# Moving the routing of the first part of each expert stage into the mixing stage ahead of it

## The chip, the cores and the metric

One core of a Trainium2 chip. Its engines are TensorE (PE in the profile, its weight loads PEld), VectorE (DVE), ScalarE (ACT), GpSimd (POOL) and SyncE (SP), which only issues transfers. The metric is the device time of one execution in microseconds; the median of three runs counts.

## The reference

Eight layers, each added to its input, over 8 batches of 512 tokens with 128 features. Four are mixing layers, four are expert layers:

```python
x = L0_attn_a_x
x = x + _L0_attn_a_ref(_layernorm(x), ...)   # RWKV: a scan over time
x = x + _L0_ffn_ref(_layernorm(x), ...)      # 8 experts, top 1, hidden 512, gelu
x = x + _L0_attn_b_ref(_layernorm(x), ...)   # attention, 16 heads of 8
x = x + _L0_ffn_ref(_layernorm(x), ...)
x = x + _L1_attn_a_ref(_layernorm(x), ...)   # laplacian attention
x = x + _L1_ffn_ref(_layernorm(x), ...)      # 8 experts, top 2, hidden 256, relu
x = x + _L1_attn_b_ref(_layernorm(x), ...)   # Mamba
x = x + _L1_ffn_ref(_layernorm(x), ...)
```

An expert layer of the first kind takes, for each token, the expert of the largest logit and multiplies its output by that logit's softmax value; the second kind takes the two largest and divides their weights by their sum:

```python
logits = x @ Wr + br
idx = jnp.argmax(logits, axis=-1)
gates = jnp.take_along_axis(jax.nn.softmax(logits, axis=-1), idx[..., None], axis=-1)[..., 0]
for ei in range(e):
    h = jax.nn.gelu(xf @ W1[ei] + b1[ei], approximate=False)
    out = out + (h @ W2[ei] + b2[ei]) * (gf * (idxf == ei))[:, None]
```

## The kernel before

**Stages.** The kernel runs the eight layers as stages (STAGES): rwkv, top1, heads, top1, laplace, top2, mamba, top2. The residual m.x (4096 tokens, 128 x 128 tiles side by side, four tiles a batch) stays in SBUF. Each engine has its own program for each stage, ordered by semaphores; between two stages every engine drains, adds one to s.stage and waits for the four others (between, the records "L1957").

**A mixing stage** runs in rounds: body(new, now, late, done) works on up to four batches at once, each one step further (rounds, or rounds_unrolled for the heads). The last two or three rounds only drain the pipeline, and engines wait for one another in them. In the heads' stage a batch is 16 slots of work, one head each; in Mamba's, 32 steps.

**An expert stage** works on tokens in sorted order. The batches are split in parts (PARTS: 3 and 5 batches for top-1; 2, 3 and 3 for top-2), and each part is routed and sorted by itself. For a part:
- statistics (VectorE, L365 to L374), inverse deviations (GpSimd, L535), normalising to f.xn (VectorE, L379);
- transposes (TensorE, L255) and their copy (ScalarE, L324), logits (TensorE, L270), 4 tiles a batch;
- route: the largest logit, one-hot rows f.hot, exponentials on ScalarE (L339), gates;
- ranks: two matmuls with f.hot (L277, L278); places: where each token goes in the sorted order, f.index (L450), and the owner of each group (L452);
- scatter (GpSimd, L541): one indirect transfer for each 128 rows, so lanes = 4 x batches x top.

The sorted rows are padded so that each group of 128 belongs to one expert: groups = lanes + 7. A chunk is up to four groups. SyncE loads a chunk (L584) once all the scatters of its part have landed, TensorE transposes it one chunk ahead (turn_sorted), and the loop over all groups of the stage follows: VectorE copies the expert's weights to a ring of five slots (fill_slot, L463), four groups ahead; TensorE runs the first layer (L288) and, two groups later, the second (L296); ScalarE the activation (L332); VectorE adds the bias and stores the sum (keep, L475). A top-1 group has 4 x 128 hidden features, a top-2 group 2 x 128.

**The way back.** In a top-1 stage GpSimd sends each group of results to its tokens (send_back, L559), one indirect transfer a group, 46 a stage; SyncE fetches them by batch (L595) and VectorE adds them times the gate (L486). In a top-2 stage SyncE stores chunks and GpSimd gathers, one indirect transfer a lane (L552), 64 a stage. GpSimd's queue in order is: inverse deviations, the scatters of all parts, then the send-backs or gathers. After the first top-1 stage ScalarE clears the heads' stack (heads_fill, L796 and L797) once the last second layer is done.

The order in which VectorE routes before its loop is this:

```python
    for p, part in enumerate(f.parts):
        if p + 1 < len(f.parts):
            statistics(f.parts[p + 1])
        route(p, part)
        places(p, part)
        if p + 1 < len(f.parts):
            normalise_part(p + 1, f.parts[p + 1])
```

so that every part is routed before the first group, the second beside the scatters of the first.

## Time and profile before

| | |
|---|---|
| median of 3 runs | 2233.64 us (2233.52 to 2234.12) |
| profiled execution, its own time | 2230.0 us |
| its span, mean granted clock of TensorE | 2228.0 us, 0.832 |
| busy: TensorE, VectorE, ScalarE, GpSimd | 74%, 75%, 48%, 49% |

The stages in the trace, by the last addition to x of each (us from the span's start):

| stage | ends at | first scatter | first matmul of an expert | last indirect transfer begins |
|---|---|---|---|---|
| RWKV | 158.0 | | | |
| top-1 | 315.7 (ScalarE's fill) | 183.0 | 207.6 | 303.5 |
| heads | 832.2 | | | |
| top-1 | 985.1 | 854.1 | 878.4 | 974.2 |
| Laplace | 1133.4 | | | |
| top-2 | 1332.2 | 1154.6 | 1200.4 | 1326.2 |
| Mamba | 2023.9 | | | |
| top-2 | 2222.1 (output follows) | 2045.1 | 2090.9 | 2217.3 |

A timeline row reads: start us, duration us, engine, line of the kernel, operation, out<-in, shapes, how many are merged, and in brackets the idle time before it and what ended it. A row of groups has, behind the bars, busy us and mean ns of one, then the idle time before them with what ended it. A duration of TensorE for several records is from the first's start to the last's modelled end; the step between two starts is the better measure of rate.

### The profile page before, as it was taken

To read this page: it belongs to the slowest core of one execution; us is meant where nothing else is said; L and a number is where in the kernel's file an instruction comes from. 1 tells how busy PE (TensorE), PEld (TensorE's weight loads), DVE (VectorE), ACT (ScalarE), POOL (GpSimd) and SP (SyncE) were. 2 spreads that over 40 slices of the span, in tenths; PEclk is the share of its full clock that TensorE was granted. 3 is DMA by queue.
4 is the path that set the end of the run, shared out by engine and by line. 5 is a ranking of instruction groups with operands and counts; after the bars stand their busy time and mean duration, and the time that the engine had idled before them with its cause. 6 is when DMAs were issued, how large, how long until landed. Compare 5 with 4: busy or idle time off the path is not lost. (4 is left out here: it accounts for less than half of the span.)

```text
span 2228.0 us, 28443 instructions
## 1 busy us (share of the span) xinstructions
PE 1651.1 (74%) x8402; PEld 976.7 (44%) x8402; DVE 1663.3 (75%) x3348; ACT 1060.0 (48%) x2010; POOL 1089.6 (49%) x875
## 2 busy tenths in 40 slices
PE   5637946999999986965546924887888898884692
PEld 2326931323332326953436922443444444433692
DVE  7986557888888825557766653899999999997664
ACT  4433640666666772638813613534434444431361
POOL 5545751211222005843127761667666666674776
PEclk8756976999999995977756966988997898896696
DMA  8703324333333201330003620000000000000363
GB/s 249 113 3 59 89 61 52 45 45 45 45 42 44 28 2 46 87 116 0 0 13 104 169 68 29 0 1 0 1 1 0 0 1 0 0 0 15 104 168 105
DMA packets 150618, 108.69 MB, mean 49 GB/s; under 512 B 16744, under 2 KB 141936, under 8 KB 150352
## 3 DMA queue, kind: packets, MB, share of 16 engines
q1 hardware_dynamic: 137296, 80.00, 17.9%
q0 software_dynamic: 13184, 27.06, 3.9%
q8 instruction: 60, 0.98, 0.2%
q14 instruction: 78, 0.64, 0.1%
HBM read 42.97 MB, written 44.38 MB: 39 GB/s over the span
## 5 line engine op out<-in xcount | busy, mean ns | idle before, releaser
L1562 POOL TENSOR_TENSOR m_hc<-m_state,bc 128x512 f32<-128x512 f32 x256 | 378.0, 1477 | 215.8 <-DVE m_state L1505 215.8
L974 DVE TENSOR_REDUCE maxima<-banks 128x1 f32<-128x512 f32 x512 | 320.1, 681 | 46.5 <-PE banks L824 45.4
L1432 ACT ACTIVATE banks<-banks,rates 128x512 f32<-128x512 f32 x256 | 168.7, 661 | 341.7 <-PE banks L1278 341.1
L932 ACT ACTIVATE h_p<-banks 128x512 f32<-128x512 f32 x512 | 274.2, 597 | 112.8 <-PE banks L832 111.4
L1505 DVE TENSOR_TENSOR_SCAN m_state<-banks,m_drive 128x512 f32<-128x512 f32 x256 | 309.8, 1211 | 22.1 <-ACT banks L1432 20.4
L332 ACT ACTIVATE hid<-banks,slot 128x128 f32<-128x128 f32 x708 | 211.5, 367 | 122.5 <-PE banks L288 122.2
L824 PE MATMUL banks<-ks,qs 128*128 128x512 bf16 x512 | 204.9, 403 | 41.0 <-DMA qs<-nothing 22.2
L288 PE MATMUL banks<-xt,slot 128*128 128x128 f32 x1416 | 213.1, 287 | 23.0 <-DVE slot L463 15.0
L296 PE MATMUL banks<-slot,hid 128*128 128x128 f32 x1416 | 202.3, 278 | 0.0
L288 PEld LDWEIGHTS banks<-xt,slot 128*128 128x128 f32 x1416 | 185.1, 198 | 32.6 <-issue 28.2
L832 PE MATMUL banks<-qs,ks 128*128 128x512 bf16 x512 | 190.5, 381 | 4.3 <-ACT h_p L932 2.5
L1269 PE MATMUL banks<-high,choose 128*128 128x512 f32 x256 | 148.5, 580 | 57.0 <-DVE m_drive L1499 39.9
L475 DVE TENSOR_TENSOR ys<-banks,slot 128x128 f32<-128x128 f32 x262 | 76.3, 291 | 150.9 <-PE banks L296 149.3
L296 PEld LDWEIGHTS banks<-slot,hid 128*128 128x128 f32 x1416 | 181.3, 194 | 0.0
L1499 DVE TENSOR_TENSOR m_drive<-banks,bc 128x512 f32<-128x512 f32 x256 | 171.3, 669 | 11.2 <-PE banks L1270 11.0
L1027 POOL TENSOR_TENSOR h_less<-less_rest,zero 8x512 bf16<-8x512 f32 x16 | 16.5, 1029 | 326.8 <-DVE less_rest L981 326.8
L1277 PE MATMUL banks<-high,choose 128*128 128x512 f32 x256 | 127.0, 496 | 44.9 <-DVE m_state L1505 44.2
L541 POOL DMA_INDIRECT sorted_x<-xn,index x128 | 127.1, 993 | 55.7 <-issue 38.2
L324 ACT ACTIVATE xt<-banks 128x512 f32<-128x512 f32 (+1 forms) x100 | 58.7, 587 | 199.9 <-PE banks L255 198.7
L552 POOL DMA_INDIRECT yg<-sorted_y,index x128 | 127.2, 994 | 48.6 <-issue 45.7
L824 PEld LDWEIGHTS banks<-ks,qs 128*128 128x128 bf16 x512 | 50.0, 98 | 222.5 <-DVE maxima L974 160.7
L841 PE MATMUL banks<-h_p,h_v 128*32 128x512 f32 x1024 | 136.4, 605 | 5.8 <-ACT h_p L932 5.5
(260 smaller groups left out, 3212.1 us busy)
## 6 DMA issues: line engine op xcount, KB each, us to landing
xg<-sorted_x SPq DMA_DIRECT2D x38, 256.0 KB
sorted_y<-ys SPq DMA_DIRECT2D x38, 256.0 KB
qs<-part SPq DMA_DIRECT2D x144, 64.0 KB
ks<-part SPq DMA_DIRECT2D x144, 64.0 KB
sorted_x<-zeros SPq DMA_DIRECT2D x3, 1984.0 KB, 15.6
xg<-rows SPq DMA_DIRECT2D x20, 258.0 KB
t1w<-in_t1w SPq DMA_DIRECT2D x16, 256.0 KB, 6.1
yg<-home SPq DMA_DIRECT2D x16, 256.0 KB
```

The lines of the kernel that those rows point to most:

```text
L288: last = pe.matmul(m.bank[2 + g % 3][:, n * P:(n + 1) * P], f.slot[:, g % SLOT_RING, n * P:(n + 1) * P], x, start=True, stop=True)
L296: last = pe.matmul(m.bank[5 + g % 3][:, 0:P], f.hid[:, g % 3, n, :], f.slot[:, g % SLOT_RING, (NB + n) * P:(NB + n + 1) * P], start=n == 0 ...
L332: act.activation(f.hid[:, g % 3, n, :], m.bank[2 + g % 3][:, n * P:(n + 1) * P], f.func, bias=bias).then_inc(f.hidden, 1)
L824: pe.matmul(m.bank[bank][:, :], f.qs[:, h, head, tile * P:(tile + 1) * P], f.ks[:, h, head, :], start=True, stop=True).then_inc(f.ring_mad ...
L832: pe.matmul(m.bank[5 + item % SHIFTED_BANKS][:, :], f.ks[:, h, head, tile * P:(tile + 1) * P], f.qs[:, h, head, :], start=True, stop=True) ...
L932: act.activation(f.p[:, slot % 2, j, :], m.bank[5 + item % SHIFTED_BANKS][:, :], ACT.Exp, scale=1.0 / math.sqrt(HD)).then_inc(f.exps, 1)
L974: dve.reduce_max(f.maxima[:, tile, head:head + 1], m.bank[bank][:, :], AX_X).then_inc(f.ring_read, 1)
L1269: pe.matmul(m.bank[4 + n % 2][:, :], chosen, f.high[:, h, 1, half, :], start=True, stop=False)
L1432: act.activation(m.bank[2 + n % 2][:, :], m.bank[2 + n % 2][:, :], ACT.Exp, scale=f.rates[:, col:col + 1]).then_inc(f.decays, 1)
L1499: dve.tensor_tensor(f.drive[:, n % 4, :], m.bank[4 + n % 2][:, :], f.bc[:, b[1] % 2, 0, :], ALU.mult).then_inc(f.driven, 1)
L1505: dve.tensor_tensor_scan(f.state[:, n % 4, :], m.bank[2 + n % 2][:, :], f.drive[:, n % 4, :], 0.0, ALU.mult, ALU.add).then_inc(f.states, 1)
L1562: pool.tensor_tensor(f.hc[:, n % 8, :], f.state[:, n % 4, :], f.bc[:, now[1] % 2, 1, :], ALU.mult).then_inc(f.weighed, 1)
```

## The change

1. **A front.** Part 0 of each expert stage is routed in the last rounds of the mixing stage ahead of it: front_tensor, front_scalar and front_vector are generators that the mixing stage's programs advance (Beside.until) at given rounds or slots. Statistics, normalising, transposes, logits, choosing, gates, ranks and places keep their work; GpSimd's inverse deviations too. Their buffers get memory of their own; transposed tokens go to m.xn.
2. **Scatter at once.** GpSimd counts itself as drained at the mixing stage's end and issues the scatters of part 0 before it waits for the others.
3. **Spread.** The last part is routed inside the loop over groups: at group numbers start + k one batch is normalised (start is 3 for top-1, 2 for top-2), three groups later transposed, then logits, choose, gates, exponentials, and ranks and places at start + n + 6 for n batches: group 13 for top-1, 11 for top-2. The middle part of top-2 is still routed ahead of the loop, now behind the filling of the first four slots.
4. **Parts and banks.** Top-1 parts are 4 and 4 batches: 16 scatters each, and 46 groups as before. All transposes of the expert stage use one PSUM bank, so each waits for the copy of the one before; logits and ranks use bank 1.
5. GpSimd's order in a top-1 stage is now: scatter of part 1, then the send-backs (the scatter of part 0 went ahead). heads_fill waits for the last sum rather than the last second layer. Two masks fewer are made (CONSTANTS), and a gap in the heads' memory goes (HEADS_GAP).

```diff
-PARTS = {1: (3, 5), 2: (2, 3, 3)}
+PARTS = {1: (4, 4), 2: (2, 3, 3)}
...
+SPREAD_FROM = {1: 3, 2: 2}
+class Spread:
+    def __init__(self, part, top):
+        self.part, start, n = part, SPREAD_FROM[top], len(part.batches)
+        self.normalise = {start + k: k for k in range(n)}
+        self.tokens = {start + 3 + k: i for k, i in enumerate(part.batches)}
+        self.logits = {g + 1: i for g, i in self.tokens.items()}
+        self.choose, self.gates, self.exps = start + n + 2, start + n + 3, start + n + 4
+        self.ranks = self.places = start + n + 6
...
+def turn(pe, m, f, i, sources, banks):
+    if i >= 2 or banks[0] == banks[1] and i:
+        pe.wait_ge(f.turn_kept, f.base.turn_kept + i - int(banks[0] != banks[1]))
...
+def front_tensor(pe, m, f, tokens_at, ranks_at):
+    part = f.parts[0]
+    for k, i in enumerate(part.batches):
+        yield tokens_at[k]
+        if i == 0:
+            f.arrive(pe)
+        turn_tokens(pe, m, f, 0, i)
+        if k:
+            logits(pe, m, f, 0, i - 1)
+    yield tokens_at[len(part.batches)]
+    logits(pe, m, f, 0, part.batches[-1])
+    yield ranks_at
+    ranks(pe, m, f, 0)
...
+def front_vector(dve, m, f, at):
+    f.tally = Tally(dve, f.steps, f.base.steps)
+    yield at[0]
+    part_statistics(dve, m, f, f.parts[0])
+    if f.top == 2:
+        part_statistics(dve, m, f, f.parts[1])
+    yield at[1]
+    normalise_part(dve, m, f, 0)
+    yield at[2]
+    f.arrive(dve)
+    choose(dve, m, f, 0)
+    yield at[3]
+    gates(dve, m, f, 0)
+    yield at[4]
+    places(dve, m, f, 0)
...
     for g in range(len(f.groups)):
+        if f.spread:
+            if g in f.spread.normalise:
+                normalise_part(dve, m, f, last, f.spread.normalise[g])
+            if g == f.spread.choose:
+                choose(dve, m, f, last)
+            if g == f.spread.gates:
+                gates(dve, m, f, last)
+            if g == f.spread.places:
+                places(dve, m, f, last)
...
+    if f.early:
+        inverse_deviations(pool, m, f, last)
+        for p in range(1, last + 1):
+            scatter(pool, f, p)
...
     if f.back:
         for g in range(len(f.groups)):
             send_back(g)
...
 def rwkv_tensor(pe, nc, m, s, f, stage):
+    front = Beside(front_tensor(pe, m, f.ahead, (0, 0, 0, 0, 0), 1))
...
+        if now and not new:
+            pe.wait_ge(f.k_kept, BATCHES)
+            front.until(0)
+        if late and not now:
+            front.until(1)
...
 def rwkv_vector(dve, nc, m, s, f, stage):
+    front = Beside(front_vector(dve, m, f.ahead, (0, 2, 3, 3, 3)))
...
         if late:
+            if ending:
+                front.until(2)
             dve.tensor_tensor(f.num[:, :], f.e[:, h, 3, :], v, ALU.mult).then_inc(f.terms, 1)
...
+        if now and not new:
+            front.until(0)
+        if ending:
+            front.until(3)
...
 def rwkv_pool(pool, nc, m, s, f, stage):
+        if late and not now:
+            front_inverses(pool, m, f.ahead)
...
 heads:   front_tensor (4, 5, 6, 7, 8), 11; front_scalar (4, 5, 6, 7), 10; front_vector (0, 2, 9, 11, 11)
 laplace: front_tensor (0, 0, 0), 1;        front_scalar (0, 0), 1;        front_vector (0, 1, 2, 2, 3)
 mamba:   front_tensor (NG+9, NG+9, NG+10), NG+20;                         front_vector (NG, NG+6, NG+20, NG+20, NG+20)
...
-                between(pool, n)
+                if n + 1 < len(stages) and stages[n + 1] in (TOP1, TOP2) and f.ahead.early:
+                    pool.drain().then_inc(s.stage, 1)
+                    f.ahead.arrive(pool)
+                    scatter(pool, f.ahead, 0)
+                    pool.wait_ge(s.stage, 4 * (n + 1))
+                else:
+                    between(pool, n)
```

(The three lines "heads", "laplace" and "mamba" stand for the same edit in those stages' programs, with their turns.)

## Rows read from the trace of the kernel before

**Rows 1.** Groups of instructions, GpSimd, 205 to 304.5 us (busy, mean ns | idle before)

```profile
L559 POOL DMA_INDIRECT home<-ys,home x46 | 53.0, 1153 | 16.9 <-issue 10.7 <-DVE ys L475 6.2
...
L541 POOL DMA_INDIRECT rows<-xn,index x20 | 23.3, 1167 | 13.0 <-DVE index L450 7.2 <-issue 5.2 <-DVE ys L475 0.6
```

**Rows 2.** Timeline of the first top-1 stage, all engines

```profile
167.20 3.17 DVE L379 TENSOR_SCALAR xn<-x,mean,rstd 128x128 f32<-128x128 f32 x12 [2.38 <-POOL rstd L535]
...
183.04 1.20 POOL L541 DMA_INDIRECT rows<-xn,index  x1 [4.16 <-DVE index L450]
...
183.17 5.28 DVE L379 TENSOR_SCALAR xn<-x,mean,rstd 128x128 f32<-128x128 f32 x20
...
197.23 0.96 POOL L541 DMA_INDIRECT rows<-xn,index  x1 [0.31 <-issue]
...
202.48 2.13 PE L255 MATMUL banks<-ident,xg 128*128 128x128 f32 x8 [1.38 <-DMA xg<-rows]
...
205.41 0.96 POOL L541 DMA_INDIRECT rows<-xn,index  x1 [7.22 <-DVE index L450]
...
207.61 0.77 PE L288 MATMUL banks<-xt,slot 128*128 128x128 f32 x2 [3.00 <-DVE slot L463]
...
301.71 7.03 ACT L796 ACTIVATE qs<-zeros 64x8192 f32<-64x8192 f32 x1 [1.54 <-PE banks L296]
...
303.50 0.96 POOL L559 DMA_INDIRECT home<-ys,home  x1 [0.30 <-issue]
```

**Rows 3.** Windows: busy us (instructions) of PE, PEld, DVE, ACT, POOL; granted clock; DMA share; GB/s

```profile
213.00:237.00 24.00, 24.00 (x217) 24.00 (x217) 13.26 (x29) 16.27 (x55) 19.13 (x17) 1.00 0.17 54
...
788.00:831.00 43.00, 37.48 (x220) 10.22 (x216) 4.16 (x14) 36.38 (x70) 2.18 (x2) 1.00 0.01 1
```

**Rows 4.** Timeline inside the first top-1 loop, PE and DVE

```profile
213.12 0.29 DVE L475 TENSOR_TENSOR ys<-banks,slot 128x128 f32<-128x128 f32 x1 [3.19 <-PE banks L296]
...
222.29 0.60 PE L255 MATMUL banks<-ident,xg 128*128 128x128 f32 x4
...
222.72 1.06 PE L288 MATMUL banks<-xt,slot 128*128 128x128 f32 x8
...
235.76 0.29 DVE L475 TENSOR_TENSOR ys<-banks,slot 128x128 f32<-128x128 f32 x1 [0.59 <-PE banks L296]
```

**Rows 5.** Timeline of the last rounds of RWKV

```profile
145.87 1.22 DVE L689 TENSOR_TENSOR_SCAN sum_w<-exps 128x512 f32<-128x512 f32 x1 [1.22 <-ACT exps L666]
...
149.78 1.46 POOL L744 TENSOR_TENSOR rwkv_ew<-exps,sum_wv 128x512 f32<-128x512 f32 x1 [1.16 <-DVE sum_wv L698]
```

**Rows 6.** Timeline of the heads' last round and of the second top-1 stage

```profile
816.35 0.26 DVE L989 RECIPROCAL h_inverse<-banks 128x16 f32<-128x16 f32 x1 [8.92 <-PE banks L855]
...
854.11 1.06 POOL L541 DMA_INDIRECT rows<-xn,index  x1 [4.14 <-DVE index L450]
...
974.19 0.96 POOL L559 DMA_INDIRECT home<-ys,home  x1 [0.30 <-issue]
```

**Rows 7.** Timeline of Laplace's end and the top-2 stage behind it

```profile
1132.69 0.69 DVE L1181 TENSOR_TENSOR x<-banks,x 128x512 f32<-128x512 f32 x1 [4.79 <-PE banks L1133]
...
1144.58 0.23 DVE L402 COPY lg<-banks 128x64 f32<-128x64 f32 x1 [1.17 <-PE banks L270]
...
1154.55 1.06 POOL L541 DMA_INDIRECT sorted_x<-xn,index  x1 [8.79 <-DVE index L450]
...
1154.79 3.38 DVE L379 TENSOR_SCALAR xn<-x,mean,rstd 128x128 f32<-128x128 f32 x12
...
1175.52 0.18 DVE L450 CAST index<-dest 128x24 uint32<-128x24 f32 x1
...
1265.13 0.99 POOL L552 DMA_INDIRECT yg<-sorted_y,index  x1 [4.13 <-issue]
```

**Rows 8.** Timeline of Mamba's end and the last stage's first scatter

```profile
2017.35 0.75 DVE L1512 SCALAR_TENSOR_TENSOR m_y<-m_x,skip,banks 128x512 f32<-128x512 f32 x1 [2.82 <-PE banks L1287]
...
2045.06 1.08 POOL L541 DMA_INDIRECT sorted_x<-xn,index  x1 [8.78 <-DVE index L450]
```

More of the change, by code:

```diff
@@ L749, in body @@
             normalise(pool, nc, m, s, ahead, stage)
+        if late and not now:
+            front_inverses(pool, m, f.ahead)
     rounds(pool, body, 4)
@@ L896, in body @@
                 turn_maxima(now, 0)
+            if former and not now:
+                front.until(slot)
         if former:
@@ L941, in body @@
                 minus_maxima(now, 0)
+            if former and not now:
+                front.until(slot)
         if former:
@@ L1011, in body @@
                 rest_of_maxima(now, 0)
+            if former and not now:
+                front.until(slot)
         if former:
@@ L1033, in body @@
             normalise(pool, nc, m, s, new, stage)
+        if former and not now:
+            front_inverses(pool, m, f.ahead)
         if former:
@@ L1135, in body @@
             last.then_inc(f.out, 1)
+        if now and not new:
+            pe.wait_ge(f.queries, BATCHES)
+            pe.wait_ge(f.values_biased, BATCHES)
+            front.until(0)
+        if late and not now:
+            front.until(1)
     rounds(pe, body, 4)
@@ L1167, in body @@
             act.activation(f.size[:, h, :], f.y[:, h, :], ACT.Abs).then_inc(f.absolutes, 1)
+        if now and not new:
+            front.until(0)
+        if late and not now:
+            front.until(1)
     rounds(act, body, 4)
@@ L1176, in laplace_vector @@
     ahead = Steps(dve, f.ahead_steps, 3)
+    front = Beside(front_vector(dve, m, f.ahead, (0, 1, 2, 2, 3)))
     def body(new, now, late, done):
+        if late and not now:
+            front.until(1)
         if done:
@@ L1363, in body @@
                 result(former, None)
+            if former and not now:
+                front.until(NG + n)
     pe.wait_ge(f.chosen, 1)
@@ L1435, in body @@
                 beside.until(n)
+            if former and not now:
+                front.until(NG + n)
     rounds(act, body)
@@ L1541, in body @@
                 take_statistics(dve, nc, m, s, after(new, 1), stage, steps)
+            if former and not now:
+                front.until(NG + n)
     rounds(dve, body)
@@ new lines, in experts_plan @@
+            for p, part in enumerate(f.parts):
+                part.banks = (0, 0, 1, 1) if f.early else (0, 1, 2 + 2 * p, 3 + 2 * p)
+            if f.early:
+                f.parts[0].banks = FRONT_BANKS[stages[n - 1]]
+            f.spread = Spread(f.parts[-1], top) if f.early else None
+            f.ahead_parts = range(int(f.early), len(f.parts) - int(f.early))
+            f.token_turn, f.chunk_turn = turns(f)
+            f.gate, f.index, f.owner, f.parts[0].deviations, f.parts[0].buffers = fronts[top]
```

480 lines of the change are left out of this document (300 added, 180 removed).

## Prediction, written before the changed kernel was timed

> **What bounds the kernel now.** The page is read first for its slices: no engine is full over the span (VectorE 75%, TensorE 74%), so the time is a sum of eight stages with different limits, and only the stages the change touches matter. Next come the groups of instructions of the first top-1 stage [rows 1]. What the reader is to see there is not a busy share but a queue: GpSimd issues 20 scatters and 46 send-backs, 66 indirect transfers, and its idle time between them is mostly "issue", 0.30 us after each. Then the same stage in order of time [rows 2]. There is a serial front first: normalising starts at 167.20, the first scatter leaves at 183.04, the last of 12 at 197.23, the rows are back and being transposed at 202.48, and the first matmul of an expert is at 207.61. The second part is routed beside the 12 scatters, and its scatters leave at 205.41, before the loop begins. From there GpSimd works almost without pause until its last send-back at 303.50 + 0.96 = 304.5: (304.5 - 205.4) / 66 = 1.50 us each, or 1.45 without the 3.5 us of real pauses. So the GpSimd queue is as long as the loop and ends with it. Third, the windows and the loop's rhythm [rows 3, 4]: TensorE is busy in 24.00 of 24 us at a granted clock of 1.00. A group takes (235.76 - 213.12) / 12 = 1.89 us, and everything put into the loop on TensorE is paid in full. The top-2 stages are a chain on GpSimd too: scatters from 1154.55 to about 1240, then 64 gathers, with one pause of 4.1 us for stores [rows 7].
>
> **The first top-1 stage, with the RWKV stage ahead of it.** The front moves into the last rounds of the RWKV stage. Its statistics of 16 tiles (about 4.5 us; the estimate is from the 12-tile normalising, 3.17 us in rows 2, and the seven small operations at 0.17) stand before the scan that now starts at 145.87, which was waiting 1.2 us; so the scan starts at about 149.2, 3.3 us later. GpSimd's inverse deviations are queued behind its last product (149.78 + 1.46 before, so about 154.6 now) and take some 2.9 us. VectorE normalises right behind its own scans, ahead of the product that starts the batch's last chain, and waits for them: 157.6 [rows 5]. From the start of normalising to the first scatter the rows give 15.8 us for 12 tiles (167.20 to 183.04) and 22.2 for 20 (183.17 to 205.41), so 19.0 for 16: first scatter at 176.7 instead of 183.04. On the way RWKV's last output matmuls wait in TensorE's queue behind the token transposes; the stage ends near 177.5. Sixteen scatters at 1.265 us (12 took 183.04 to 198.2) end at 196.9; loading and the step to the transposes take 4.3 us (198.2 to 202.48); with one bank for both transposes the second waits for the first's copy, and the first expert matmul is at about 204.3, 3.3 us earlier than now. Bounds: no gain at all (the tail grows by everything that is moved), or 10 us if the tail's engines were free.
>
> Then the loop, where the cost is. The second part is now routed inside the loop: VectorE computes its places ahead of group 13's sum, that is behind the sum of group 12. That sum stands at 235.76, 28.2 us after the first expert matmul (207.61). To this come TensorE's transposes and logits of 4 batches: four transposes take 0.43 us at full clock (222.29 to 222.72) four logits count as the eight records of a group's first layer, of the same weight loads, 0.9 us (half of 1.89) [rows 4]; 4 x 1.33 and 0.6 for the ranks make 5.9 us. Then VectorE fills a slot (0.8) and places (3.8). So the indices of part 2 are ready at 204.3 + 38.7 = 243.0, where they are now ready at 205.4. Until then GpSimd has nothing to do, and behind its wait stand all 46 send-backs. It has 16 + 46 = 62 transfers left. At 1.45 us that is 90; since TensorE will stand still for some 20 us (below), VectorE copies no slots then and about 17 of them go at 1.265: 87 us, end 330.0, against 304.5. TensorE asks for the first chunk of part 2 at group 20: 204.3 + 20 x 1.89 + 5.9 = 248.0. The scatters end at 264.5, the load 4.3 later, so it waits about 21 us and starts group 20 at 269.3; 25 steps of 1.89, the 5.5 us from a group's first matmul to its sum (207.61 to 213.12) and 3.7 for the early additions in VectorE's queue put the last sum at 325.7. ScalarE's two fills of the heads' stack (7.03 us the first, [rows 2], and one like it) follow the last sum: 339.7. VectorE's additions end 9.4 us after the last send-back now, one batch less then, so 338.3. The stage ends at 339.2 to 339.7 where it now ends at 315.7: **+23.5 us**, bounds +12 (routing ready 8 us earlier, 1.35 us a transfer) and +33 (all transfers at 1.50, tail +5).
>
> A rule of the Trainium skill speaks to the rate. [Rows 1] show 1.15 us for a transfer in the loop, and [rows 2] 0.96 for one outside it. SBUF — State Buffer, section "SBUF: two separate sides", says that a VectorE float32 copy between SBUF tensors holds a port that GpSimd needs to write descriptors, which then wait until the copy is over. With one slot copy of some 0.8 us a group, full blocking would make about 1.8 us of each transfer and 112 us of the 62; the rows' 1.45 says that most of a copy is hidden, and the sum goes by that.
>
> **The second top-1 stage, behind the heads.** Here VectorE is idle in the last round (4.16 us busy of 43 [rows 3]) and hides its part. TensorE (37.48) and ScalarE (36.38) are not: 5.9 us of transposes, logits and ranks find about 0.3 us of slack a slot, so the round grows by some 4.5 (bounds 1 and 7). Places stand at slot 11, behind the additions now at 816.35 [rows 6] and the ranks: indices near 827, when the stage has ten more us to run, and the scatters go at once, since GpSimd is drained early: 827.3 instead of 854.11. They end at 847.5; the first expert matmul is at about 854.9 where it is now at 878.4. This is the largest gain of the change, and the loop spends it: indices of part 2 at 854.9 + 39.3 = 894.2, 87 us of transfers, end 981.2 against 974.19 + 0.96 = 975.2; with one batch of additions less, **+5.0 us** (bounds -6 and +13).
>
> **The two top-2 stages.** Behind Laplace: statistics of two parts (6 us) and normalising (2.1) fall into VectorE's 4.8 us waits for the output matmuls, so the last x addition, now at 1132.69, comes 3.1 + 0.7 us later, and the places (3.8 us, my estimate as in the loop above) follow it: first scatter at 1141.2 instead of 1154.55 [rows 7]. But part 1 is still routed in the stage: 3.6 us of slots and 3.4 of statistics, then from normalising to indices 20.9 us (1154.79 to 1175.7): 1170, while the 16 scatters end at 1162. GpSimd stands 8 us. After it 48 scatters at 1.32 (63.4) and 64 gathers (81.3, their pause for stores gone since the loop is far ahead): 1314.7 where it now ends at 1327.2, **-12.5 us** (bounds -17 and -6). Part 2's routing in the loop is hidden: its indices come near 1194, while GpSimd has scatters until 1201. Behind Mamba: the statistics end 3.2 us after the sum that VectorE now takes up at 2017.35, so the output matmuls end at about 2026.4; two batches at half clock (2 x 1.33 x 2, 5.3 us) and the chain from the logits to the first scatter (1144.58 to 1154.55, 10.0) follow: 2041.7 instead of 2045.06 [rows 8], stand-still 8 us as above, end 2215 instead of 2218.2: **-3.2 us** (bounds -8 and +4).
>
> **The sum**, against the profiled execution (span 2228.0, its own time 2230.0): 23.5 + 5.0 - 12.5 - 3.2 = +12.8, 2242.8. The median of the runs, 2233.64, is 3.6 us above that execution, so 2246.
>
> **The rivals.** *The top-1 loops are set by TensorE alone* (the other side): if the second part's indices came early enough for GpSimd to follow, the stages would move by -3.3 + 5.9 and -23.5 + 5.9, together -15, and with -15.7 from the top-2 stages the kernel is at 2203. It decides at the time of the indices: 62 transfers at 1.45 have to fit ahead of the last sum, so they are needed 12 us after the first expert matmul. For it speaks that GpSimd is idle in the loop's beginning; against, that VectorE can't place before group 12's sum, 28 us in [rows 4]. *The top-1 losses are about half* of what I price (faster descriptors while TensorE stands, tails that hide more): sum near zero, 2229 to 2238. *The tails swallow the fronts*: the scatters start no earlier than now, because what is moved lengthens each mixing stage by as much; +6 and +27 for the top-1, +13 and +3 for the top-2 stages, 2296. For it: in my own working the RWKV stage grows from 158 to 177.5; against: VectorE's idle time behind the heads.
>
> **How the numbers follow.** Forecast 2246, own range 2238 to 2262, 0.68; half losses 0.12; TensorE alone, with what lies between it and today, 0.13; swallowed fronts 0.07. The range 2231 to 2262 holds 0.8. What a measurement can tell is 0.2%, 4.5 us: slower 0.74, within 0.12, faster 0.14.
>
> **What would show it.** In the changed trace: the first stage's first scatter near 177, the second's some 27 us earlier than today once the first stage's loss is taken off; in each top-1 stage a TensorE wait of about 20 us for the load of part 2 some 44 us into the loop, a GpSimd wait of about 45 us ahead of its second scatters, and send-backs back to back to the end. In the top-2 stages a GpSimd wait of about 8 us after 16 scatters and none for stores. It is wrong if the send-backs catch up before the last group, if TensorE's wait is under 10 us, or if the RWKV stage ends before 165.

## The result, and the profile after

The changed kernel takes 2258.1 us (median of 4 runs, 2255.1 to 2259.6), the kernel before 2233.7: a ratio of 1.0096, with a 95% interval of 1.0075 to 1.0118. It is slower, as forecast, and by more: the medians differ by 24.4 us where the forecast of 2246 says 12.4. The time lies inside the range 2238 to 2262, near its upper end. The two profiled spans differ by 28.0 us (2256.0 and 2228.0) where the sum said +12.8; 3.6 of these belong to the profile before, which is that much shorter than its median. Stage by stage, from the two traces, with e1, e6, e9 and e12 of the experiments beside them (us of each stage; a mixing stage ends with its last addition to x, the first top-1 stage with ScalarE's second fill, the other expert stages with their last addition):

```
                 RWKV  top-1  heads  top-1  Laplace  top-2  Mamba  top-2  rest   span
before          158.0  157.6  516.6  152.9    148.3  198.8  691.7  198.2   5.9  2228.0
after           178.3  171.2  521.7  154.8    152.8  184.5  694.6  192.1   6.0  2256.0
e1 ahead        178.0  151.8  522.3  137.9    151.4  184.3  694.6  192.5   5.9  2218.7
e6 ordered      177.9  148.3  522.1  135.7    151.0  184.4  694.6  192.4   5.9  2212.3
e9 two splits   158.3  159.5  521.8  136.6    150.8  184.7  694.2  191.9   5.8  2203.6
e12 gates last  158.0  157.9  522.6  133.0    151.5  184.0  698.1  191.3   5.8  2202.2
```

Taken in pairs as in the prediction, after against before: +33.9 (forecast +23.5), +7.0 (+5.0), -9.8 (-12.5), -3.2 (-3.2).

First the groups of GpSimd in the changed kernel, 176 to 345 us, against [rows 1] (busy, mean ns | idle before):

```profile
L723 POOL DMA_INDIRECT home<-ys,home x46 | 52.2, 1134 | 15.2 <-issue 11.3 <-DVE ys L610 3.3 <-DVE home L605 0.6
L699 POOL DMA_INDIRECT rows<-1_1xn,front1index x16 | 17.4, 1090 | 50.2 <-DVE front1index L559 45.6 <-issue 4.0 <-DVE ys L610 0.6
L699 POOL DMA_INDIRECT rows<-front1xn,front1index x16 | 16.9, 1054 | 26.2 <-DVE front1index L559 21.6 <-issue 4.6
```

A transfer costs what it did before (1134 ns against 1.15 us). What is new is the 45.6 us of idle time in front of the second scatters, ended by the indices. The same stage in order of time, against [rows 2]:

```profile
156.46 4.19 DVE L477 TENSOR_SCALAR front1xn<-x,front1mean,front1rstd 128x128 f32<-128x128 f32 x16 [4.06 <-POOL front1rstd L685]
...
176.97 0.17 DVE L559 CAST front1index<-front1dest 128x16 uint32<-128x16 f32 x1
...
178.04 1.20 POOL L699 DMA_INDIRECT rows<-front1xn,front1index  x1 [21.61 <-DVE front1index L559]
...
204.87 1.11 PE L287 MATMUL banks<-ident,xg 128*128 128x128 f32 x4 [24.18 <-DMA xg<-rows]
...
207.65 4.65 PE L349 MATMUL banks<-xt,slot 128*128 128x128 f32 x24
...
247.58 0.17 DVE L559 CAST front1index<-1_1dest 128x16 uint32<-128x16 f32 x1
...
248.04 1.03 POOL L699 DMA_INDIRECT rows<-1_1xn,front1index  x1 [45.60 <-DVE front1index L559]
...
270.36 0.96 POOL L723 DMA_INDIRECT home<-ys,home  x1 [0.30 <-issue]
...
274.30 1.11 PE L287 MATMUL banks<-ident,xg 128*128 128x128 f32 x4 [18.70 <-DMA xg<-rows]
...
275.21 1.92 PE L349 MATMUL banks<-xt,slot 128*128 128x128 f32 x8
...
333.51 0.95 POOL L723 DMA_INDIRECT home<-ys,home  x1 [1.04 <-DVE ys L610]
...
335.21 0.29 DVE L610 TENSOR_TENSOR ys<-banks,slot 128x128 f32<-128x128 f32 x1 [0.74 <-PE banks L357]
...
335.54 7.03 ACT L988 ACTIVATE qs<-zeros 64x8192 f32<-64x8192 f32 x1 [3.63 <-DVE ys L610]
...
336.48 0.96 POOL L723 DMA_INDIRECT home<-ys,home  x1 [0.30 <-issue]
```

The reader sees the chain of the forecast: indices of part 2 at 247.6, 40 us after the first expert matmul; its scatters; TensorE waiting 18.70 us for the load; the last sum at 335.5; the fills of 7 us each behind it, to 349.5. And one thing that was forecast otherwise: the first expert matmul is at 207.65, where it was before, not at 204.3. The windows of this loop (busy us and instructions of PE, PEld, DVE, ACT, POOL; granted clock; DMA share; GB/s) are to be read against [rows 3]:

```profile
250.00:275.00 25.00, 6.30 (x52) 6.11 (x53) 3.74 (x9) 3.43 (x12) 19.51 (x19) 0.68 0.22 69
274.30:279.70 5.40, 5.40 (x26) 5.40 (x27) 0.83 (x2) 1.74 (x5) 4.18 (x5) 0.50 0.24 83
...
290.00:324.00 34.00, 34.00 (x308) 34.00 (x306) 19.48 (x49) 23.09 (x78) 27.07 (x23) 1.00 0.32 96
...
327.50:334.30 6.80, 5.63 (x26) 5.66 (x27) 1.77 (x7) 1.14 (x4) 4.85 (x5) 0.50 0.11 39
```

The granted clock is 0.50, the lower level, in the first 5.4 us behind the wait, then 1.00 until 327.5, and 0.50 once more in the last groups; before, it was 1.00 to the last sum at 301.7. Now the second top-1 stage and the top-2 stages, against [rows 6 to 8]:

```profile
861.62 1.06 POOL L699 DMA_INDIRECT rows<-front1xn,front1index  x1 [20.51 <-DVE front1index L559]
...
889.16 5.20 PE L349 MATMUL banks<-xt,slot 128*128 128x128 f32 x24
...
929.74 1.03 POOL L699 DMA_INDIRECT rows<-3_1xn,front1index  x1 [44.80 <-DVE front1index L559]
...
955.14 1.12 PE L287 MATMUL banks<-ident,xg 128*128 128x128 f32 x4 [16.24 <-DMA xg<-rows]
...
1016.65 0.96 POOL L723 DMA_INDIRECT home<-ys,home  x1 [0.30 <-issue]
...
1183.11 1.06 POOL L699 DMA_INDIRECT sorted_x<-front2xn,front2index  x1 [15.39 <-DVE front2index L559]
...
1211.81 1.03 POOL L699 DMA_INDIRECT sorted_x<-5_1xn,front2index  x1 [6.30 <-DVE front2index L559]
...
2071.24 1.08 POOL L699 DMA_INDIRECT sorted_x<-front2xn,front2index  x1 [17.51 <-DVE front2index L559]
```

The scatters of the second top-1 stage start 9.6 us ahead of the heads stage's end (871.2), and the same waits of 45 and 16 us stand in the loop. In the top-2 stages GpSimd waits 6.3 us for indices behind its first 16 scatters (1211.81), and hardly for stores (0.3 us).

### The profile page after: what moved, and what is told of

It is laid out like the page before. It is cut to its first block and busy times, and to the rows that moved or that the text cites. A ratio compares the mean times of both kernels' runs of the same rounds, so it can differ in the third digit from the quotient of the medians.

```text
span 2256.0 us, 28410 instructions
## 1 busy us (share of the span) xinstructions
PE 1638.5 (73%) x8355; PEld 970.6 (43%) x8402; DVE 1661.2 (74%) x3346; ACT 1064.6 (47%) x2014; POOL 1084.5 (48%) x875
## 5 line engine op out<-in xcount | busy, mean ns | idle before, releaser
L349 PE MATMUL banks<-xt,slot 128*128 128x128 f32 x1416 | 222.5, 295 | 27.1 <-issue 25.8
L1016 PE MATMUL banks<-ks,qs 128*128 128x512 bf16 x470 | 190.4, 408 | 41.9 <-DMA qs<-nothing 23.1
L349 PEld LDWEIGHTS banks<-xt,slot 128*128 128x128 f32 x1416 | 194.4, 207 | 36.3 <-issue 33.0
L357 PE MATMUL banks<-slot,hid 128*128 128x128 f32 x1416 | 209.1, 284 | 0.0
L357 PEld LDWEIGHTS banks<-slot,hid 128*128 128x128 f32 x1416 | 188.6, 201 | 0.0
L716 POOL DMA_INDIRECT yg<-sorted_y,front2index x128 | 126.4, 987 | 39.0 <-issue 39.0
L1497 PEld LDWEIGHTS banks<-high,choose 128*128 128x128 f32 x256 | 55.4, 216 | 169.9 <-DVE m_drive L1735 116.5
L723 POOL DMA_INDIRECT home<-ys,home x92 | 104.9, 1141 | 29.2 <-issue 22.6
```

Of the source, the lines that this page charges most:

```text
L349: last = pe.matmul(m.bank[2 + g % 3][:, n * P:(n + 1) * P], f.slot[:, g % SLOT_RING, n * P:(n + 1) * P], x, start=True, stop=True)
L357: last = pe.matmul(m.bank[5 + g % 3][:, 0:P], f.hid[:, g % 3, n, :], f.slot[:, g % SLOT_RING, (NB + n) * P:(NB + n + 1) * P], start=n == 0 ...
L716: pool.indirect_dma_start(f.yg[:, v, :], None, f.yd[p][0:part.groups * P, :], bass.IndirectOffsetOnAxis(ap=f.index[:, v:v + 1], axis=0)).t ...
L1016: pe.matmul(m.bank[bank][:, :], f.qs[:, h, head, tile * P:(tile + 1) * P], f.ks[:, h, head, :], start=True, stop=True).then_inc(f.ring_mad ...
L1497: pe.matmul(m.bank[4 + n % 2][:, :], chosen, f.high[:, h, 1, half, :], start=True, stop=False)
```

## Experiments

Theory: the loss sits in the top-1 stages, because the spread makes part 2's indices late; its load then comes late and TensorE, ScalarE's fills and the additions shift behind it. Rivals: the longer last rounds of RWKV and heads; the queue of 62 transfers; the single bank and the split of 4 and 4. Single profiles differ where no edit is, too (the Mamba stage, the same in the changed kernel and all experiments, took 689.7 to 699.5 us; the first top-1 stage, routed as before in e4, e7, e8, e9 and e12, 157.3 to 159.5), so stages are compared in the traces and totals by the ratios. The single bank is not taken out alone in any run; it stands in the second top-1 stage of e9 and e12, which takes 136.6 and 133.0 us for 152.9, so it is no large cost there.

**e1.** The second top-1 part is routed ahead of the loop, all fronts stay:

```diff
-            f.spread = Spread(f.parts[-1], top) if f.early else None
-            f.ahead_parts = range(int(f.early), len(f.parts) - int(f.early))
+            f.spread = Spread(f.parts[-1], top) if f.early and top == 2 else None
+            f.ahead_parts = range(int(f.early), len(f.parts) - int(f.spread is not None))
```

> The changed kernel with one thing undone: in the top-1 stages the second part is routed ahead of the expert loop (as in the kernel before) instead of being spread over its groups; all four fronts stay. Theory (late indices: places of the second part wait for group 12, so GpSimd idles 45 us and TensorE waits 19 and 16 us for the load): the second part's indices stand near 203 instead of 247.6 us and near 896 instead of 929 us, the GpSimd idle times and TensorE's waits for a load inside the loops are gone, the first top-1 stage ends about 20 to 30 us earlier and the second about 20, 2205 to 2228 us in all, likeliest 2217. Rival (the longer last rounds of the RWKV and heads stages are the loss): nothing of them is touched, so 2250 us or more. Rival (one bank for the turns and parts of 4 and 4 batches slow the loop): also 2245 or more.

Measured 2223.4 us, ratio 0.9953 (0.9938 to 0.9967): faster than before. The first top-1 stage ends at 329.8 instead of 349.5, the second takes 137.9 instead of 154.8. The theory holds and the rivals that leave this edit out fall as the main loss: the spread costs 36.3 us in the two stages, 35 between the medians. It is not the whole loss of the first stage, which still ends 14 us later than before. The indices of part 2 came at 221.4, not near 203 as I had expected. The rows show what is left over:

```profile
216.69 0.80 PE L314 MATMUL banks<-1_1hot,causal 128*128 128x128 f32 x2 [2.29 <-DVE 1_1hot L488]
...
217.71 1.06 PE L287 MATMUL banks<-ident,xg 128*128 128x128 f32 x4
...
220.43 5.10 PE L349 MATMUL banks<-xt,slot 128*128 128x128 f32 x24
```

The first chunk (its last scatter was issued at 198.18) is turned only at 217.71, because part 2's tokens and ranks stand ahead of it in TensorE's queue. GpSimd makes part 2's deviations behind the scatters of part 1, at 199.15.

**e2.** No front in the RWKV stage, the rest as in the changed kernel (`FRONT_BANKS` without "rwkv").

> The changed kernel without the front in the RWKV stage alone: the first top-1 stage routes both parts (4 and 4 batches) behind the stage boundary, the other three fronts and the spread of the second top-1 stage stay. Theory: the RWKV stage ends near 158 us again (178.3 in the changed kernel), the first top-1 stage near 322 instead of 349.5, so 2230 us (2224 to 2238). Rival (parts of 4 and 4 are what slows the top-1 stages): the first top-1 stage stays at 335 us or later and the total at 2243 or more. Rival (the first front costs nothing beside the spread): 2255 or more.

Measured 2237.9 us, ratio 1.0015 (1.0002 to 1.0027): at the upper end of what the theory gave. RWKV ends at 157.6 and the top-1 stage at 323.3, 26 us earlier than in the changed kernel. Not all of that is the front: without it this stage has no spread either. Against e1, which has the front and no spread, the stage ends 6.5 us earlier; by one trace of each, that is what this front costs there. But with 4 and 4 it is still 7.7 us later than before with 3 and 5: both parts are routed in turn, and 16 scatters go before the first load.

**e3.** GpSimd sends the first 12 groups back in its idle time, ahead of the scatters of part 2.

```diff
     if f.early:
         inverse_deviations(pool, m, f, last)
+        if f.back:
+            for g in range(12):
+                send_back(g)
         for p in range(1, last + 1):
             scatter(pool, f, p)
```

> The changed kernel, but in the top-1 stages GpSimd sends the first 12 groups back before it scatters the second part, in the time in which it waits for the indices. Theory (what costs is that the load of the second part comes late, then the last sum and what follows it): the 12 send-backs are done before the indices stand, scatters and loads of the second part stay where they are, 50 instead of 62 transfers follow, the last send-back ends some 17 us earlier (near 320 us), and the stage ends move by 5 us at most: 2252 to 2260. Rival (the queue of 62 back-to-back transfers sets the stage ends): both top-1 stages end 10 to 17 us earlier, 2224 to 2238.

Measured 2260.3 us, ratio 1.0126 (1.0108 to 1.0144), no gain. The queue is 12 shorter and the stages take 169.2 and 154.5 us, against 171.2 and 154.8:

```profile
271.78 1.12 PE L287 MATMUL banks<-ident,xg 128*128 128x128 f32 x4 [16.21 <-DMA xg<-rows]
...
304.14 0.96 POOL L723 DMA_INDIRECT home<-ys,home  x1 [0.83 <-DVE ys L610]
...
333.01 7.03 ACT L991 ACTIVATE qs<-zeros 64x8192 f32<-64x8192 f32 x1 [3.55 <-DVE ys L610]
...
334.04 0.96 POOL L723 DMA_INDIRECT home<-ys,home  x1 [0.30 <-issue]
```

GpSimd now waits 0.83 us for each sum, and nothing ends earlier but for what the load came earlier (2.5 us). My own number here, a last send-back near 320, was wrong: send-backs cannot overtake the sums. The 62 transfers back to back were a symptom, not the bound.

**e4.** Only the fronts and spreads of the top-2 stages; top-1 with 3 and 5, as before.

> Only the half of the change that concerns the top-2 stages: fronts in the Laplace and Mamba stages, none in the RWKV and heads stages; the top-1 parts are 3 and 5 batches and route as in the kernel before. Theory (the changed kernel's gains are all in the two top-2 stages, 9.8 and 3.2 us, and the losses in the two top-1 stages): 2220.5 us (2217 to 2225). Rival (the kernel's other changes of buffers and banks cost something everywhere): 2228 or more. Rival (the heads stage's front pays by itself): then the total is above what a kernel with the heads front and the second part routed ahead gives.

Measured 2221.5 us, ratio 0.9945 (0.9929 to 0.9962), as the theory said: what the change gains, it gains here. One surprise: the heads stage takes 520.2 us without any front, where before it took 516.6. The windows of the whole stage, before and then e4:

```profile
315.60:832.20 516.60, 448.28 (x2368) 142.39 (x2368) 388.38 (x738) 309.75 (x586) 88.84 (x71) 0.94 0.30 39
```

```profile
315.20:835.40 520.20, 453.29 (x2368) 144.39 (x2368) 388.31 (x738) 309.66 (x586) 88.76 (x71) 0.93 0.31 39
```

The same matmuls, and 5 us more of TensorE at a slightly lower granted clock, all in the first two batches. So of the +5.1 us of that stage in the changed kernel the last round accounts for about 3 (from the last of the 512 maxima to the end 48.2 us, against 45.1 before and 45.1 in e4), and about 2 are not the front's. Why the clock differs there stays open.

**e5.** The spread begins at group 0 instead of 3 (`SPREAD_FROM = {1: 0, 2: 2}`).

> The changed kernel with the spread of the second top-1 part begun at group 0 instead of group 3 (SPREAD_FROM for top-1 is 0), so that its places are made behind group 10 instead of 13; nothing else. Theory (the stage ends follow the time at which the indices of the second part stand): indices near 239 instead of 247.6 us and 8 us earlier in the second stage too, TensorE's waits for the load inside the loops shrink from 19 and 16 us to about 11 and 8, each top-1 stage ends 7 to 9 us earlier: 2242 us (2237 to 2249). Rival (the work of the spread slows the loop wherever it stands, the wait is only where it shows): less than 4 us in all, 2254 or more.

Measured 2246.9 us, ratio 1.0059 (1.0039 to 1.0079). A dose of the same thing: the indices come at 240.1, 7.5 us earlier; TensorE's waits fall from 18.7 and 16.2 to 13.6 and 13.7 us, the stages from 171.2 and 154.8 to 164.5 and 150.8. The time follows the indices, in the second stage by less than I had expected (4.0 us for 7 to 9, with a wait of 13.7 for about 8).

**e6.** As e1, but part 2's routing is taken out of every queue's way: statistics before the slots, GpSimd's deviations between two scatters of part 1, ranks and exponentials inside the first groups.

```diff
+        if f.routed_beside and g == RANKS_AT:        # 3; ScalarE: EXPS_AT, 1
+            ranks(pe, m, f, last)
...
+                        scatter(pool, f.ahead, 0, range(f.ahead.first_scatters))
+                        pool.wait_ge(s.stage, 4 * (n + 1))
+                        inverse_deviations(pool, m, f.ahead, len(f.ahead.parts) - 1)
+                        scatter(pool, f.ahead, 0, range(f.ahead.first_scatters, f.ahead.parts[0].lanes))
```

> All four fronts; the second top-1 part is routed ahead of the loop, but kept off the way to the first expert matmul: VectorE takes its statistics before it fills the slots, GpSimd makes its deviations between two scatters of part 1, and TensorE multiplies its ranks behind group 2 (ScalarE its exponentials behind group 0) instead of ahead of the first group. The run with the second part routed ahead showed the first expert matmul at 220.4 us with the load there at 204, and at 884.2 with the load there at 867. Theory (there the first group waits behind part 2's tokens and ranks in TensorE's queue, and the loop then takes 95 us whatever is done): first expert matmul near 206 us, first top-1 stage end near 315 (329.8 in that run), the second stage some 9 us shorter as well (137.9 us there from the heads stage's end to the last addition): 2197 us (2190 to 2204). Rival (the loop is then held by GpSimd's 78 transfers): send-backs end later than the last sum by 10 us or more, 2206 to 2215. Rival (the RWKV stage's longer tail cannot be earned back): first top-1 stage end stays above 322.

Measured 2217.5 us, ratio 0.9932 (0.9911 to 0.9952). The interval overlaps that of e1, so the totals do not tell the two apart; in the traces the top-1 stages are 3.5 and 2.2 us shorter. It is 20 us short of the theory's number. The first stage ends at 326.2, as the rival on RWKV's longer tail said:

```profile
185.68 2.93 POOL L702 TENSOR_TENSOR 1_1rstd<-1_1var,minus_half 128x16 f32<-128x16 f32 x1 [3.00 <-DVE 1_1var L478]
...
196.92 1.11 PE L289 MATMUL banks<-ident,1_1xn 128*128 128x128 f32 x4 [16.58 <-DVE 1_1xn L485]
...
209.57 1.11 PE L289 MATMUL banks<-ident,xg 128*128 128x128 f32 x4 [1.55 <-DMA xg<-rows]
...
209.88 0.37 DVE L496 TENSOR_TENSOR 1_1hot<-1_1eq,1_1col 128x128 f32<-128x128 f32 x1
...
212.34 4.28 PE L351 MATMUL banks<-xt,slot 128*128 128x128 f32 x24
...
217.29 0.28 DVE L524 TENSOR_REDUCE 1_1col<-1_1ex 128x16 f32<-128x128 f32 x1 [7.04 <-ACT 1_1ex L411]
...
221.92 0.96 POOL L716 DMA_INDIRECT rows<-1_1xn,front1index  x1 [16.74 <-DVE front1index L567]
```

Two things are read from them. Part 2's tokens no longer hold TensorE: they reach it at 196.9, the last of their logits ends at 208.0, and it then waits 1.55 us for the load. That load is late by my own edit. GpSimd stands 3.0 us for the statistics and works 2.9 on the deviations between its scatters, so SyncE issues the load at 206.6, where in e1 it did at 201.4. And the choice stands at 210.3, but VectorE then waits 7.04 us for the exponentials, which my edit had put behind group 0 in ScalarE's queue: so the indices are no earlier than in e1 (221.5 against 221.4).

**e7, e8.** Fronts in heads, Laplace and Mamba, parts of 3 and 5; e7 with e1's order, e8 with e6's.

> Fronts in the heads, Laplace and Mamba stages, none in the RWKV stage; top-1 parts of 3 and 5 batches, the second routed ahead of the loop in both stages. Theory: the first top-1 stage ends at 315 us as in the kernel before, the second takes about 138 to 141 us from the heads stage's end (152.9 before, 137.9 with all fronts and the second part routed ahead), the rest as in the changed kernel: 2206 us (2201 to 2211). Rival (the gain of the heads front is eaten by its 3 us longer last round and the second part of 5 batches): 2215 or more.

> The same with the second part of the second top-1 stage kept off the way to the first expert matmul, as in the ordered kernel. Theory: the first expert matmul of that stage comes 9 us or more earlier, and the end with it: 2197 us (2192 to 2203), within 3 us of the ordered kernel with all four fronts if the RWKV front gives and takes the same. Rival (GpSimd's transfers bound the second stage then): 2203 to 2208.

Measured 2217.4 us, ratio 0.9927 (0.9904 to 0.9950), and 2220.0 us, 0.9934 (0.9914 to 0.9955). The first top-1 stage ends at 316.9 and 315.9 as expected. The second takes 147.0 and 147.3 us, not 138: TensorE waits 6.3 and 7.5 us for the load there, since 3 batches make 19 groups, too few to cover what follows the indices: from these to the first transpose behind the load it is 34.0 us in both traces, with 20 scatters in it, and the indices stand only at 874.5 and 874.1. So e7 came out where its rival had it, which had named the second part of 5 batches but not the wait. e8 missed both its numbers (2192 to 2203, and 2203 to 2208 for the rival): its order brings the first expert matmul to 864.7 from 873.2 and gains nothing while that wait ends last.

**e9.** What the others point to: no RWKV front, 3 and 5 in the first top-1 stage, 4 and 4 in the second, e6's order there.

```diff
+LATE_PARTS = (3, 5)
-            for batches in PARTS[top]:
+            for batches in (PARTS[top] if top == 2 or stages[n - 1] in FRONT_BANKS else LATE_PARTS):
```

> Fronts in the heads, Laplace and Mamba stages; the first top-1 stage splits 3 and 5 as in the kernel before, the second 4 and 4, its second part routed ahead of the loop and kept off the way to the first expert matmul (as in the ordered kernel). From the stages of the other runs: 158 + 158 for the first two (e7, e8), 522 for heads, 135.7 for the second top-1 stage (e6), 151 + 185 + 690 to 697 + 192 + 6 behind it: a span of 2197 to 2204 us, and medians have been 3 to 6 us above the profiled spans, so 2205 us (2200 to 2211), 1.3% below the kernel before. Rival (what the second stage gains with 4 and 4 hangs on the first stage's split too): 2212 or more, no better than e7 and e8.

Measured 2208.0 us, ratio 0.9893 (0.9876 to 0.9909): it beats both kernels, 1.1% below the one before. Its second top-1 stage:

```profile
830.10 1.06 POOL L722 DMA_INDIRECT rows<-front1xn,front1index  x1 [20.52 <-DVE front1index L573]
...
864.00 3.83 PE L357 MATMUL banks<-xt,slot 128*128 128x128 f32 x24
...
873.44 0.95 POOL L722 DMA_INDIRECT rows<-3_1xn,front1index  x1 [16.96 <-DVE front1index L573]
```

The indices come 9 us behind the first expert matmul instead of 40, and no wait for a load is left in the loop.

**e12.** e9, with the wait found in e6 taken out: exponentials ahead of group 0, ranks ahead of group 1, gates behind the places.

```diff
-EXPS_AT, RANKS_AT = 1, 3
+EXPS_AT, RANKS_AT = 0, 1
...
         choose(dve, m, f, p)
-        gates(dve, m, f, p)
         places(dve, m, f, p)
+        gates(dve, m, f, p)
```

> The kernel with two splits (e9), with three places of the second top-1 stage's routing changed: ScalarE's exponentials ahead of group 0's activations instead of group 1's, TensorE's ranks ahead of group 1 instead of 3, and VectorE makes the gates behind the places instead of ahead of them. In e9 the choice stands at 862.2 us, but VectorE waits 6.7 us for the exponentials, which ScalarE makes at 868.6 behind group 0 and a table load, and only then makes the places; TensorE waits for the late slots at group 4 (875.5 instead of about 871). Theory (that wait is what the loop's start loses): indices of part 2 near 869 us instead of 873.0, the fifth group's first layer 3 to 4 us earlier, the stage 132 to 134 us instead of 136.6, total 2201 to 2207. Rival (TensorE's early ranks or the exponentials ahead of group 0 only move the wait): stage within 1 us of 136.6, total 2208 or more. The totals are too near each other for the ratios to tell; the stage in the trace does.

Measured 2206.1 us, ratio 0.9874 (0.9854 to 0.9894). By the totals it can't be told from e9; the stage takes 133.0 instead of 136.6 us, as the theory said, with the indices 3.1 us earlier in the stage. One trace of each stands behind that:

```profile
868.81 0.17 DVE L573 CAST front1index<-3_1dest 128x16 uint32<-128x16 f32 x1
...
869.49 0.29 DVE L530 TENSOR_REDUCE 3_1col<-3_1ex 128x16 f32<-128x128 f32 x1
```

**e10.** e6 with 3 and 5 in both top-1 stages and all four fronts.

> The ordered kernel with all four fronts, but parts of 3 and 5 batches in both top-1 stages: does the RWKV front pay with the small first part? Theory (behind the RWKV front the first expert matmul cannot come before the one of the kernel before, at 207.6 us, since ScalarE's and VectorE's front work delays the last batch of RWKV by 20 us, and what the smaller first part and its 12 early additions give back is 3 to 5 us): first top-1 stage end 319 to 323 us, above the 315 to 317 of the kernels without that front; second top-1 stage 147 us as in e7 and e8; 2221 us (2214 to 2228). Rival (the small first part was what was missing): first top-1 stage end below 314.

Measured 2235.5 us, ratio 1.0012 (1.0000 to 1.0023), worse than I expected by 14. The first stage ends at 331.8:

```profile
219.65 0.96 POOL L716 DMA_INDIRECT rows<-1_1xn,front1index  x1 [23.60 <-DVE front1index L567]
...
253.69 1.12 PE L289 MATMUL banks<-ident,xg 128*128 128x128 f32 x4 [7.96 <-DMA xg<-rows]
```

Here the wait of e7 stands in both stages (7.96 and 6.35 us), and I had left it out again. Neither split made the RWKV front pay.

**e11.** The changed kernel, with ScalarE's last two token copies behind RWKV's last logarithm and exponential.

```diff
-    front = Beside(front_scalar(act, m, f.ahead, (0, 0, 0, 0), 1))
+    front = Beside(front_scalar(act, m, f.ahead, (0, 0, 1, 1), 1))
```

> The changed kernel, but ScalarE copies the transposed tokens of the last two front batches behind the logarithm and exponential of RWKV's last batch instead of ahead of them. In the changed kernel the denominator stands at 161.9 us and the logarithm starts at 166.7, behind four copies. Theory (ScalarE's queue is what delays the last batch): logarithm near 163.5, the last x addition at 175 to 177 instead of 178.3, but the last front logits 3 to 4 us later, so that the indices of part 1 stay within 2 us of 177.0 and the total within 4 us of the changed kernel. Rival (the delay is VectorE's own front work): logarithm and x addition move by less than 1 us.

One execution, 2254.1 us, which by itself cannot tell 4 us. ScalarE in the changed kernel and then in e11:

```profile
164.80 0.60 ACT L394 ACTIVATE xn<-banks 128x512 f32<-128x512 f32 x1 [1.86 <-PE banks L287]
165.42 1.28 ACT L837 ACT_TABLE_LOAD   x1
166.71 0.63 ACT L837 ACTIVATE rwkv_log<-rwkv_den 128x512 f32<-128x512 f32 x1
```

```profile
159.93 1.28 ACT L837 ACT_TABLE_LOAD   x1
...
161.39 0.63 ACT L837 ACTIVATE rwkv_log<-rwkv_den 128x512 f32<-128x512 f32 x1 [0.18 <-DVE rwkv_den L894]
...
163.87 1.06 ACT L394 ACTIVATE xn<-banks 128x512 f32<-128x512 f32 x2
```

The logarithm comes 5.3 us earlier, but the last x addition and the indices of part 1 only 1.8, the first expert matmul 2.2 (205.4); the stage ends at 346.2 instead of 349.5. So ScalarE's queue was part of the delay. What takes most of it back is read from the changed kernel's trace:

```profile
170.13 2.08 PE L810 MATMUL banks<-wo,rwkv_rw 128*128 128x128 f32 x8 [2.15 <-DVE rwkv_rw L912]
...
177.61 0.69 DVE L897 TENSOR_TENSOR x<-banks,x 128x512 f32<-128x512 f32 x1
```

The output matmuls are over at 172.2, but the addition to x stands behind the front's choice, gates and places in VectorE's queue, and these wait for the last logits. In e11 it starts at 175.8, again right behind the places.

## Why the prediction was right in direction and short in size

**The mechanism held.** Late indices, GpSimd idle 45.6 us (forecast about 45), TensorE's wait of 18.7 us (about 21), 48 us into the loop (about 44), a growing RWKV stage (178.3, forecast 177.5): e1 and e5 show that this chain carries the loss. Taken by its letter, one sign of being wrong came up: in the first stage the send-backs did catch up before the last group, with waits of 1.04 and 0.75 us for the third-last and second-last sum. That is the near tie of the two ends that the forecast had, not another mechanism. The end of the RWKV stage was right by its number and not by its reason: the forecast had the output matmuls wait in TensorE's queue, and the rows under e11 show the last addition waiting 5.4 us in VectorE's. The rival "tails swallow the fronts" fell in all stages but the first, where the scatters start 5 us earlier but the first expert matmul does not.

**First top-1 stage, 10.4 us short.** From the rows: the last sum is 9.5 us later than forecast (335.2 for 325.7) and the fills 0.3 longer; the rest, 0.6, is that the sum had booked the lower of its two ends, and rounding. Of the 9.5:
- 3.3: the first expert matmul, 207.65 for 204.3. The step "from the start of normalising to the first scatter 19.0 us" was the front's own chain and forgot what is in ScalarE's queue. Normalising started earlier than forecast, at 156.46, and the first scatter came later, at 178.04. e11 gets 2.2 of the 3.3 back.
- 1.3: the places, 40.0 us behind that matmul for 38.7. The steps of groups 6 to 10 took up to 3.7 us. (By group 20 the loop was 4.3 us behind its forecast, which the wait hides.)
- 1.3: from the indices to group 20, 27.6 for 26.3.
- 3.6: the second half, 60.0 us from group 20 to the last sum for 56.4. The forecast took all of it at full clock. From group 20's first matmul to its sum it is 7.7 us for 5.5, in the stretch at 0.50: 2.2 of the 3.6. The other 1.3 are in the last five sums, 14.5 us where 1.89 each and the 3.7 for the early additions make 13.2: TensorE stands 4.41 us behind these additions, and its last groups run at 0.50. I had counted what TensorE's waits take, but not the lower clock behind them.

**What sets the end.** The forecast let the end come from two things at 0.5 us from each other, the last sum and the 62 transfers. e3 took 12 transfers out of the queue and moved the end only by the 2.5 us that the load came earlier: in this kernel the load sets the last sum, and that the end. The rate itself was right: 62 transfers from 248.04 to 337.4 are 1.44 us each. The Trainium skill (SBUF — State Buffer, section "SBUF: two separate sides") has a VectorE float32 copy lock GpSimd out for its whole length. The trace of the changed kernel has both sorts of transfer, 0.96 us in the stretch without slot copies and up to 1.52 beside them; one, at 326.74 beside the early additions and a slot copy, took 1.95. The mean of the 62 is 1.12, far from the 1.8 for each that the forecast estimated for full blocking. The forecast set that 1.8, a duration, beside 1.45, a step from start to start with 0.30 us of issue in it; this changes nothing in its sum.

**Second top-1 stage, 2.0 us short.** With the first stage's 33.9 taken off, first scatter 827.7 (forecast 827.3), first matmul 855.3 (854.9), indices 895.4 (894.2), end 992.1 (990.1 by +5.0 on 985.1). The heads stage grew by 5.1 for 4.5, but that is luck in part: its last round grew by 3.1 only, and e4 shows that about 2 are another thing.

**Top-2 stages.** Mamba and its stage are at -3.2 as forecast. To the tenth that is luck: Mamba's part of it, +2.9, is smaller than what this stage differs by between kernels that have it alike (689.7 to 699.5). The other part, -6.1, is firm; the last stage took 191.3 to 192.5 in all of them. Laplace and its stage -9.8 for -12.5: the first scatter is 1.0 us later than forecast, and the 128 transfers and the wait (6.3 for 8) take 175.2 us to the end of the last gather for 173.5.

**The rival on the other side** ("top-1 loops set by TensorE alone", 2203) was near what the change could be: with the indices 9 and 6 us behind the first matmul of the second top-1 stage, e9 and e12 come to 2208 and 2206. That the total is so near is luck in part, since both leave the RWKV front out; with it, and the indices 9 us behind the first matmul, e6 ends its first top-1 stage 10.6 us later than before, where the rival had 2.6. Its deciding point is open. It asked for the indices 12 us behind that matmul, so that 62 transfers fit ahead of the last sum. In the changed kernel another condition decides: scatters and load of part 2 (26 us) must be over when TensorE asks for the chunk, 44 to 48 us into the loop, which allows some 18 to 22 us by my estimate. In the 4 and 4 stages the runs have indices at 9 us and less, and at 34 and more, so none shows which of the two would bind between.

## What to carry to other kernels

When a step is moved off the path and into a loop, ask when its result is wanted, and not only what it costs in the loop: here the forecast priced the work at 5.9 us of TensorE a stage, and the whole spread cost about 35 us in the two, by its lateness. A queue that runs back to back to the end may only be catching up; take work out of it before you call it the bound. And each use of a shared plan deserves its own setting: the front pays where the mixing stage's last round has idle engines (heads), not where it is one serial chain (RWKV), and the split that covers the second load depends on it.

## What the runs showed of the hardware

- A wait inside a matmul loop cost more than itself: TensorE stood 18.7 us, the granted clock fell to 0.50 (1.2 GHz) at 259.2 in that time, and it stayed there for the first 5.4 us of work, to 279.7; the group behind the wait took 7.7 us to its sum for 5.5 at full clock (2.4 GHz). The last group's matmuls, from 328.7 and nearly all at 0.50, took 6.5 us to the last sum, and before, at 1.00, 3.9 (from 297.9).
- Changing between the tables of the logarithm and the exponential cost 1.28 us each time on ScalarE, twice in RWKV's last batch (at 165.42 and 167.36); so does an exponential between two groups of the expert loop, once before it and once behind (e6, 215.66 and 217.28). The Trainium skill (ScalarE activation tables: per-element evaluation and per-set limits, section "What a function is on this engine") gives 1283 ns for two functions in different sets; the trace agrees.
- GpSimd's power of a tile took 1.04 us with 4 columns, 2.3 with 12, 2.9 with 16 and 3.57 with 20 (e10): 0.16 us a column and some 0.4 besides, on an engine whose queue holds the scatters.
